# The last 64 steps of a recurrence in chunks of 24, 22 and 18 steps, and the last store by one queue

**Profiler page.** One profiled execution on the slowest core, in us unless ns is written; L12 is line 12 of the kernel. 1 busy time (PEld: TensorE's weight loads), 2 busy tenths in 40 slices (PEclk: granted clock), 3 DMA queues, 4 the chain that ended last, 5 costly groups with the idle time before them and its releaser, 6 DMA issues.

```text
span 311.7 us, 18766 instructions
## 1 busy us (share of the span) xinstructions
PE 307.7 (99%) x8671; PEld 223.8 (72%) x8671; DVE 106.6 (34%) x553; ACT 118.5 (38%) x670; POOL 1.1 (0%) x15
## 2 busy tenths in 40 slices
PE   8999999999999999999999999999999999999996
PEld 6667777777777777777777777777777777777775
DVE  0764233232333223233241333223233231423334
ACT  3873333343333333333333333334333333333322
POOL 1000000000000000000000000000000000000000
PEclk9999999999999999999999999999999999999999
DMA  7700000000000000000000000000000000000000
GB/s 257 268 3 5 4 8 4 2 8 5 8 2 9 4 4 8 2 9 4 8 4 4 8 4 9 2 4 8 4 9 2 8 5 4 6 4 8 4 8 7
DMA packets 4414, 5.79 MB, mean 19 GB/s; under 512 B 2672, under 2 KB 2928, under 8 KB 4336
## 3 DMA queue, kind: packets, MB, share of 16 engines
q1 hardware_dynamic: 4112, 4.52, 4.4%
q10 hardware_dynamic: 224, 0.08, 0.1%
HBM read 4.07 MB, written 0.52 MB: 15 GB/s over the span
## 4 chain that ended last, share of the span: by engine, by line
PE 99%; issue 0%; DVE 0%
PE pre L456 45%; PE spare L456 24%; PE z L456 14%; PE y L456 13%; PE mask L456 2%; PE z L522 0%; DVE y_sb L411 0%
## 5 line engine op out<-in xcount | busy, mean ns | idle before, releaser
L456 PE MATMUL spare<-const-bfloat16-1.0 128*64 128x192 bf16 (+3 forms) x1466 | 159.8, 258 | 0.8 <-PEq L603 0.8
L456 PEld LDWEIGHTS pre<-state,head_h_sb 128*64 128x64 f32 x2044 | 101.1, 134 | 81.7 <-ACT state L257 72.4
L257 ACT ACTIVATE state<-pre 128x2 f32<-128x2 f32 x511 | 87.9, 172 | 182.4 <-PE pre L456 175.6
L456 PE MATMUL pre<-state,head_h_sb 128*64 128x2 f32 x2044 | 144.7, 208 | 0.1
L456 PEld LDWEIGHTS spare<-const-bfloat16-1.0 128*64 128x64 bf16 (+1 forms) x1466 | 78.8, 113 | 1.6 <-issue 0.8
L456 PE MATMUL y<-gm_hi,W_pair 128*64 128x64 f16 (+1 forms) x1488 | 55.5, 196 | 0.0
L456 PE MATMUL z<-hm_hi,W_pair 128*64 128x64 f16 (+1 forms) x1488 | 53.0, 196 | 0.0
L319 DVE CUSTOM_DVE_ANT_0 g_lo<-g,g_hi 128x64 f16<-128x64 f32 x48 | 10.8, 225 | 91.3 <-ACT g L282 91.3
L456 PEld LDWEIGHTS y<-gm_hi,W_pair 128*64 128x64 f16 (+1 forms) x1488 | 40.1, 112 | 0.0
L456 PEld LDWEIGHTS z<-hm_hi,W_pair 128*64 128x64 f16 (+1 forms) x1488 | 38.8, 112 | 0.3 <-DVE hm_hi L369 0.3
L456 PE MATMUL z<-hm_lo,W_pair 128*64 128x64 f16 (+1 forms) x744 | 30.6, 196 | 0.0
(11 more groups left out here) (58 smaller groups left out, 141.6 us busy)
## 6 DMA issues: line engine op xcount, KB each, us to landing
W_sb<-in_W_dram SPq DMA_DIRECT2D x3, 512.0 KB, 5.1
W_sb<-in_W_dram SPq DMA_DIRECT2D x6, 256.0 KB, 6.4
x_sb<-in_xT_dram SPq DMA_DIRECT2D x1, 480.0 KB, 7.9
out_dram<-y_sb SPq DMA_DIRECT2D x15, 32.0 KB, 1.5
b_sb<-in_bias_dram SPq DMA_DIRECT2D x1, 256.0 KB, 8.0
head_x_sb<-in_head_x_dram SPq DMA_DIRECT2D x1, 96.0 KB, 2.2
head_h_sb<-in_head_h_dram ACTq DMA_DIRECT2D x1, 65.0 KB, 2.4
small_sb<-in_small_dram SPq DMA_DIRECT2D x1, 8.0 KB, 7.7
```

The costliest lines, as they stand in the source:

```text
L257: nc.scalar.activation(state[:, q, s, :], sum_of(t, q, s), ACT.Tanh).then_inc(s_ready, 1)
L456: one = nc.tensor.matmul(out[own], weights[:, own], moving, **flags)
```

**Old kernel.**

| | us |
|---|---|
| median of 3 runs (313.31 to 313.50) | 313.44 |
| profiled execution, its own time | 313.57 |
| its span | 311.7 |
| end of the last state's tanh | 301.60 |
| start of the last y_sb on VectorE, its length | 308.69, 0.23 |
| last stores issued, by two queues | 308.94 |

**Computes.**

```python
xp = einsum('bld,de->ble', x, Wx)
step:  h_new = tanh(xt + h @ Wh)              # 512 steps, one behind the other
hs  -> router_logits = hs @ Wr + br ; expert_idx = argmax ; onehot
h   = gelu(einsum('bsd,edh->bseh', hs, W1) + b1)
y   = einsum('bseh,ehd->bsed', h, W2) + b2
out = x + einsum('bsed,bse->bsd', y, onehot)
```

**Patch.** The chunks are 14 of 32 steps, then one of 24, one of 22 and one of 18, 17 in all; the last has 36 tokens. The 148 passes of the chunk before are spread over the slots that the running chunk has: the 64-token chunk over 24 slots (8 or 9 passes, 6 beside a projection), the next over 22 (10 or 11, 6 beside a projection), the last but one over 18 (12 or 13). Filler in those slots shrinks from 192 to 64 columns. The last chunk's state is cast ahead of the routing, the residual of the chunk before it moves behind the masks, and the last store is issued by one queue. Operands of all engines shrink with the number of tokens.

```diff
-C = 32
+CHUNKS = (32,) * 14 + (24, 22, 18)
+NCH = len(CHUNKS)
+LAST = NCH - 1
+EVEN = 14
+START = [sum(CHUNKS[:c]) for c in range(NCH + 1)]
+C = max(CHUNKS)
 N = B * C
-NCH = T // C
...
-PARTS = ((16, 0, 16), (30, 16, 30), (1, 30, 32))
-LAST = NCH - 1
...
-S_XP = (9, 15, 21, 27)
+S_XP = {32: (9, 15, 21, 27), 24: (9, 13, 17, 21), 22: (9, 13, 17, 20), 18: ()}
 S_XP0 = (19, 23, 27, 30)
-ROOM = [0 if s < S_MM else 4 if s in S_XP else 6 for s in range(C)]
+FEW = {32: 4, 24: 6, 22: 6, 18: 0}
...
-def passes_behind(s):
-    return PASSES[sum(ROOM[:s]):sum(ROOM[:s + 1])]
-def slot_of(which):
-    return next(s for s in range(C) if which in passes_behind(s))
-S_GELU = [slot_of((0, k, *BIAS)) + 1 for k in range(KB)]
+def room(slots):
+    others = [s for s in range(S_MM, slots) if s not in S_XP[slots]]
+    each, more = divmod(len(PASSES) - FEW[slots] * len(S_XP[slots]), len(others))
+    return [each + (others.index(s) < more) if s in others else FEW[slots] * (s in S_XP[slots]) for s in range(slots)]
+ROOM = {slots: room(slots) for slots in S_XP}
+def slots_behind(c):
+    return CHUNKS[c + 1] if c < LAST else C
+def passes_behind(slots, s):
+    return PASSES[sum(ROOM[slots][:s]):sum(ROOM[slots][:s + 1])]
+def slot_of(slots, which):
+    return next(s for s in range(slots) if which in passes_behind(slots, s))
+S_GELU = {slots: [slot_of(slots, (0, k, *BIAS)) + 1 for k in range(KB)] for slots in ROOM}
...
-    if s in S_XP:
-        return 64 if c < LAST else 256
-    return 192
+    if s in S_XP[CHUNKS[c]]:
+        return 64
+    return 192 if CHUNKS[c] == C else 64
...
-            with sp.Fori(0, NCH // 2 - 1) as pair:
+            with sp.Fori(0, EVEN // 2) as pair:
                 for q in range(2):
                     sp.wait_ge(y_ready, 2 * pair + q + 1)
                     sp.dma_start(out[:, bass.ds((2 * pair + q) * N, N)], y_sb[:, q, :]).then_inc(stored[q], 16)
-            sp.wait_ge(y_ready, LAST)
-            sp.dma_start(out[:, (LAST - 1) * N:LAST * N], y_sb[:, 0, :]).then_inc(stored[0], 16)
-            sp.wait_ge(y_ready, LAST + 1)
-            sp.dma_start(out[0:D // 2, LAST * N:NCH * N], y_sb[0:D // 2, 1, :]).then_inc(stored[1], 16)
-            sp.wait_ge(stored[0], 16 * (NCH // 2))
-            sp.wait_ge(stored[1], 16 * (NCH // 2 + 1))
+            for c in range(EVEN, NCH):
+                sp.wait_ge(y_ready, c + 1)
+                sp.dma_start(out_of(c), y_sb[:, c % 2, 0:tokens(c)]).then_inc(stored[c % 2], 16)
+            sp.wait_ge(stored[0], 16 * (NCH - NCH // 2))
+            sp.wait_ge(stored[1], 16 * (NCH // 2))
...
             def last_masks():
+                one, n = by_expert(mask_one, LAST), tokens(LAST)
+                act.wait_ge(lo_ready, PARTS * (LAST + 1))
                 for half in range(2):
                     act.wait_ge(mask_copy_made, TILES * (half + 1))
-                    nc.scalar.mul(mask_one[:, half * HALF:(half + 1) * HALF, :], last_mask_copy(half), 1.0)\
+                    nc.scalar.mul(one[:, half * HALF:(half + 1) * HALF, :], last_mask_copy(half), 1.0)\
                       .then_inc(mask_one_ready, 1)
                 act.wait_ge(onehotT_made, TILES * (LAST + 1))
-                nc.scalar.mul(onehotT[:, :], z[:, 1, 128:128 + N], UP).then_inc(onehotT_ready, 1)
+                nc.scalar.mul(onehotT[:, 0:n], z[:, 1, 128:128 + n], UP).then_inc(onehotT_ready, 1)
                 act.wait_ge(mask_one_ready, 2 * LAST + 2)
-                nc.scalar.mul(mask_up[:, :, :], mask_one[:, :, :], UP).then_inc(mask_up_ready, 2)
+                nc.scalar.mul(by_expert(mask_up, LAST), one, UP).then_inc(mask_up_ready, 2)
...
+                for s in range(CHUNKS[c]):
+                    step(START[c] + s, c % 2, s)
                     ffn_slot(c - 1, s)
             for s in range(C):
-                ffn_slot(NCH - 1, s)
-            act.wait_ge(y_ready, NCH)
-            act.dma_start(out[D // 2:D, LAST * N:NCH * N], y_sb[D // 2:D, 1, :]).then_inc(stored[1], 16)
...
-            def split_states(c, which):
-                _, begin, end = PARTS[which]
+            def split_hi(c, which):
+                _, begin, end = parts_of(CHUNKS[c])[which]
+                dve.wait_ge(s_ready, START[c] + end)
+                nc.vector.tensor_copy(hi[:, c % 2, begin:end, :], state[:, c % 2, begin:end, :]).then_inc(hi_ready, 1)
+            def split_lo(c, which):
+                _, begin, end = parts_of(CHUNKS[c])[which]
                 own = [buf[:, c % 2, begin:end, :].rearrange("p s b -> p (s b)") for buf in (state, hi, lo)]
-                dve.wait_ge(s_ready, c * C + end)
-                nc.vector.tensor_copy(own[1], own[0]).then_inc(hi_ready, 1)
-                dve.wait_ge(hi_ready, len(PARTS) * c + which + 1)
+                dve.wait_ge(hi_ready, PARTS * c + which + 1)
                 low_part(own[2], own[0], own[1], 0).then_inc(lo_ready, 1)
 
             def split_slot(c, s):
-                for which, (slot, begin, end) in enumerate(PARTS):
-                    if slot == s:
-                        if slot >= end:
-                            split_states(c, which)
-                        elif c:
-                            split_states(c - 1, which)
-            def ffn_slot(c, q, s):
-                chunk_hi = hi[:, q:q + 1, :, :].rearrange("p o s b -> p o (s b)")
-                chunk_lo = lo[:, q:q + 1, :, :].rearrange("p o s b -> p o (s b)")
+                for which, (slot, _, _) in enumerate(parts_of(CHUNKS[c])):
+                    if slot == s and which < PARTS - 1:
+                        split_hi(c, which)
+                        split_lo(c, which)
+                if c and s == parts_of(CHUNKS[c - 1])[PARTS - 1][0]:
+                    split_hi(c - 1, PARTS - 1)
+                    split_lo(c - 1, PARTS - 1)
+            def ffn_slot(c, s):
+                n, q, s_gelu = tokens(c), c % 2, S_GELU[slots_behind(c)]
+                chunk_hi = hi[:, q:q + 1, 0:CHUNKS[c], :].rearrange("p o s b -> p o (s b)")
+                chunk_lo = lo[:, q:q + 1, 0:CHUNKS[c], :].rearrange("p o s b -> p o (s b)")
+                up, one = by_expert(mask_up, c), by_expert(mask_one, c)
...
-                if s == S_HM:
-                    dve.wait_ge(lo_ready, len(PARTS) * (c + 1))
+                if c < LAST and s == S_HM:
+                    dve.wait_ge(lo_ready, PARTS * (c + 1))
                 if c == LAST and s == S_HM:
...
-                    ffn_slot(c - 1, 1 - q, s)
+                for s in range(CHUNKS[c]):
+                    ffn_slot(c - 1, s)
                     split_slot(c, s)
                     if s == S_STORE and c > 1:
-                        add_residual(c - 2, q)
-            add_residual(NCH - 2, 0)
+                        add_residual(c - 2)
+            split_hi(LAST, PARTS - 1)
             for s in range(C):
-                ffn_slot(NCH - 1, 1, s)
-                if s == PARTS[-1][0]:
-                    split_states(LAST, len(PARTS) - 1)
-            add_residual(NCH - 1, 1)
+                ffn_slot(LAST, s)
+                if s == S_ROUTE + 1:
+                    split_lo(LAST, PARTS - 1)
+                elif s == S_HM + 2:
+                    add_residual(LAST - 1)
+            add_residual(LAST)
...
-            def project_x(c, q, i):
-                own = slice(i * N // len(S_XP), (i + 1) * N // len(S_XP))
-                tiled(pre[:, q, own], Wx_sb, x_of(c)[:, own], None, start=(i == 0), stop=True, skip_group_check=True)
-            def step(t, q, s):
+            def project_x(c, i):
+                own = slice(i * tokens(c) // 4, (i + 1) * tokens(c) // 4)
+                tiled(pre[:, c % 2, own], Wx_sb, x_of(c)[:, own], None, start=(i == 0), stop=True,
+                      skip_group_check=True)
+            def step(c, s):
+                t, q = START[c] + s, c % 2
...
+                for s in range(CHUNKS[c]):
+                    step(c, s)
+                    ffn_slot(c - 1, s)
+                    if s in S_XP[CHUNKS[c]]:
+                        project_x(c + 1, S_XP[CHUNKS[c]].index(s))
                     keep_busy(spare, fill_behind(c, s))
             for s in range(C):
-                ffn_slot(NCH - 1, 1, s)
+                ffn_slot(LAST, s)
                 if s == S_ROUTE:
                     keep_busy(spare, FILL_ROUTING, True)
                 elif s == S_MASK + 2:
-                    keep_busy(pre[:, 1, :], FILL_MASKING, True)
```

More of the change, by code:

```diff
@@ L24, with parts_of @@
 FFN_SCALE = UP * WUP
-PARTS = ((16, 0, 16), (30, 16, 30), (1, 30, 32))
-LAST = NCH - 1
+def parts_of(steps):
+    return (steps // 2, 0, steps // 2), (steps - 2, steps // 2, steps - 2), (1, steps - 2, steps)
+PARTS = 3
 S_ROUTE = 0
@@ L81 @@
 S_B = S_W2 + PIECES
-assert S_B + 2 < C
-assert sum(ROOM) == len(PASSES)
-assert S_GELU[KB - 1] + 2 < slot_of((1, KB - 1, 0, 0))
+assert sum(CHUNKS) == T and S_B + 2 < C
+assert all(sum(ROOM[slots]) == len(PASSES) for slots in ROOM)
```

(122 more changed lines are left out.)

44 lines of the change are left out of this document (22 added, 22 removed).

**Forecast.** Up to the last state the recurrence was taken to bound the kernel, a step every 0.58 us. Tail gains of 0.35 + 0.10 + 0.03 + 0.1, about 0.6 us, gave 312.8 us, range 311.9 to 313.5.

**After the run.** Run time went up by 1.6%.

The changed kernel takes 318.81 us (median of 6 runs, 317.15 to 319.38), against 313.47 us before (313.08 to 313.68): 1.0165 times the time, 95% interval 1.0141 to 1.019. It is slower by 5.3 us where 0.6 us less was forecast. Of the runs listed with their mean granted clock, the changed kernel's are spread wider than those of before: at a mean clock of 1.0 it took 317.15 us, at 0.989 it took 319.38 us.

The account below looks back on a forecast made before the run.

Parts of the forecast that it names:

- The fullest slot: Steps of the short chunks: 13 passes and one filler pair need 0.11 + 0.42 + 0.03 = 0.56 us of 0.58, no loss.
- The way to the other side: Rival: slots of 10 to 13 passes overrun the step, 0.05 us in some 25 slots, 314.0 us; chance of slower 0.11.
- One more chunk boundary costs nothing: Steps up to the last state: the added boundary between chunks was expected to cost no time.
- On TensorE almost no gain in the tail: Behind the last state: a floor near 64 cycles that fewer columns don't lower; slightly faster passes may give 0.1 us.
- hm_lo passes start 0.35 us sooner: Tail: with 9/16 of the elements, hm_hi takes 0.23 and hm_lo 0.12 us less on VectorE and ScalarE ahead of the passes.
- A wait of 0.1 us for the last gm_lo goes: Tail, behind some 133 passes: the wait for the last gm_lo disappears, 0.1 us gained.
- y_sb shrinks by 0.03: End of the tail: y_sb gets shorter by 0.03 us.
- the moved cast and residual free nothing: Moving the cast and the residual was expected to free nothing on the path.
- The store by one queue is neutral: End of the kernel: the last store by one queue, with smaller packets, was taken as neutral.

**Why the prediction was wrong.**

The main cause: TensorE's instructions arrive in blocks of 256, in dense stretches one block per 3.3 to 4.0 us, and the short chunks ask for more. A step takes 0.58 us. Before, a usual slot (what TensorE does between two steps) held 18 matmuls with 18 weight loads, 62 instructions per us, or 4.1 us per block. In the chunk of 24 steps it is mostly 24 matmuls, in the last one 30 to 32, which is 83 to 110 instructions per us, or 3.1 to 2.3 us per block. TensorE then stands still once in most blocks, with nothing to wait for: in the profiled execution eight holes, which make eight of the last 64 steps 5.9 us too long together and the last state 5.90 us late; the other 56 steps still take 0.58 us. Four measurements show it. From the end of one hole to the end of the next lie 255 or 256 instructions in each of five stretches. Each hole ends 1.3 to 1.5 us after a packet of 16.4 KB has landed on the queue that fetches instructions. The kernel before, with nothing changed but its filler cut from one pair of matmuls into six in the last two chunks (the same columns), took 322.53 us against 313.39, and with four pairs 315.65. The changed kernel without its filler pairs in the short chunks, 184 instructions fewer, took 315.36 us where the changed kernel took 318.81, each against a kernel before of 314.17 and 313.47 us.

Point by point:

- "The fullest slot, with 13 passes (a pass is a pair of matmuls on an expert's weights), needs 0.56 us of 0.58, fits barely and loses nothing." As a sum of TensorE time this was right: slots of 13 passes between two holes keep the step of 0.58 us. It is the step that failed all the same, for it took time on the array as the only limit. The supply of instructions is a second one, and it is an average over 256 instructions, so no single slot shows it.
- The way to the other side was named: TensorE might not sustain 32 matmuls in 0.58 us, some 25 slots losing 0.05 us each, 314.0 us. The direction is the measured one, the mechanism is not: TensorE did sustain 32 matmuls in 0.58 us, and no slot lost 0.05 us; 56 steps lost nothing and eight lost 0.4 to 1.4 us each. The size was too small by a factor of about five (1.2 us against 5.9), and the chance given to a slower kernel, 0.11, was low. The profile before had part of the numbers: 68 instruction packets of 1.11 MB, one per 256 TensorE instructions, and about 4.1 us per block in the dense slots. That so little room was left below 4.1 us only the holes told.
- "One more chunk boundary costs nothing": no hole lies in the first slots of a chunk, where instructions are few.
- "On TensorE almost no gain in the tail from 36 columns in place of 64, as 0.027 us is a floor": mis-sized. A pass, there a single matmul with 128x128 weights, went from 0.029 to 0.025 us when the tail ran at the full clock (16 loads in 0.40 us, 307.00 to 307.40, in the changed kernel with 128x128 weights behind the steps as well). Over 132 passes that is 0.5 us, where 0.1 was in the sum.
- "hm_lo passes start 0.35 us sooner": 0.26 us was measured in that same run (2.66 us behind the last state in place of 2.92). In all, the tail up to y_sb lost 0.92 us at the full clock, 0.44 us in the changed kernel's own profile, where 3.3 us of it ran at 1.2 GHz.
- "A wait of 0.1 us for the last gm_lo goes, and y_sb shrinks by 0.03": both as forecast. The last eight gm_lo loads start 0.40 us behind the first of the sixteen loads ahead of them (309.45 to 309.85, same kernel) in place of 0.58 (307.63 to 308.21), and 0.07 of the difference are the faster passes; y_sb took 0.20 us in place of 0.23. That the moved cast and residual free nothing was not tried alone.
- "The store by one queue is neutral": mis-sized. From the start of the last y_sb to the end the changed kernel needs 0.66 us less. With the store by one queue alone, the kernel before took 312.91 us against 313.39, ratio 0.9984 (0.997 to 0.9998).

So the gain that was forecast for the tail is there, larger than forecast, about 1.6 us at the full clock (0.92 and 0.70 in the changed kernel with wide weights). It is paid for by 5.9 us in the steps. With 128x128 weights behind the steps, which halve the expert instructions, the holes vanish, and 1.0075 times the time of before remains (315.59 us against 313.39). A change between 128x64 and 128x128 weights costs TensorE about 0.1 us, the steps grow from 0.58 to between 0.60 and 0.67 us in the full slots, and the last 64 took 1.8 us more; other executions of that kernel also had a mean clock down to 0.983. In the kernel before, with only six passes in a slot, the same wide weights left the steps at 0.58 us (313.73 us against 314.17).

The 3.3 to 4.0 us from hole to hole are, in the trace, 1.1 us or more until the next packet starts, 0.88 to 1.43 us for the packet, and 1.3 to 1.5 us from its landing to the end of the hole. What fills the first and the last of these is open, and so is how much of the changed kernel's 5.3 us is the lower clock in its tail. In the profiled execution the lower level followed a hole of 1.25 us without a matmul, but kernels without holes had a mean clock below 1.0 in some executions too.

**What to carry to other kernels.**

Beside the time of a slot on TensorE, count its instructions, loads and matmuls each as one, over some 250 instructions and not over one slot, and compare the rate with what the densest stretch of the trace has sustained; here 62 per us ran on without a hole, and 83 did not, though five slots at 109 per us ran through when a thin stretch lay ahead of them. Small matmuls, fillers above all, cost their share of that supply however few columns they have: one wide filler is better than several narrow ones. Before work is moved from an idle tail into slots that are full, look for "issue" in the chain of waits and count the instructions between two holes.

**What the runs showed of the hardware that was not expected.**

- TensorE's instructions come in blocks of 256: holes end 255 or 256 instructions apart, and from one hole to the next passed 3.3 to 4.0 us in every kernel that had holes. Behind a thinner stretch 257 instructions ran in 2.93 us without one.
- In the changed kernel a hole ends 1.3 to 1.5 us after an instruction packet of 16.4 KB has landed, and the next packet starts 1.1 us or more after the hole's end.
- The change between 128x64 and 128x128 weights takes about 0.1 us (0.21 in place of 0.11 us from the step's loads to the next load), and the change back about as much; both are free only where a slot has room.
- With 128x128 weights a pass of 36 columns takes 0.025 us and one of 64 columns 0.029 us. The Trainium skill, "TensorE: Matmul & The Clock Gate", section "Back-to-back issue gap", gives for the gap of a single matmul about 60 cycles at 2.4 GHz for all sizes up to 64 columns, with a floor near 25 ns. The 0.025 us at 36 columns agree; the 0.029 us at 64 columns do not, and there the measurement decides for a stream of loads and matmuls.
